# Unrolling the group loop of a six-layer kernel and moving its expert, mask and softplus links

## The diff under test

The group loop of the sync, tensor, scalar and vector programs becomes a Python loop, so the groups are written one behind the other (GpSimd keeps its loop). In the expert stage the hidden projections come first on TensorE, with two HID banks (4 and 1) in place of three. The z projection moves behind the shared experts' output, and dt_low, B/C and the first half of dt move behind the last expert. On ScalarE the SiLUs move behind the fourth Relu. The second half of dt and the split of dt into Relu and Abs move to the start of the attention s1 of the same group. GpSimd waits for `m_yz` before the first x0 mask and for VectorE's masks before the first s1 mask. Fillers (`keep_clock`) are added and shortened, and the rounding of the last layer's weights moves behind the first state-space stage.

```diff
-        MXC, MZ = [ps[:, i, :] for i in (5, 0)], [ps[:, i, :] for i in (6, 7)]
-        MLOW, MBC, MDT = ps[:, 1, :], ps[:, 3, :], [ps[:, i, :] for i in (1, 3)]
+        MXC, MZ = [ps[:, i, :] for i in (5, 0)], [ps[:, i, :] for i in (5, 0)]
+        MLOW, MBC, MDT = ps[:, 5, :], ps[:, 0, :], [ps[:, i, :] for i in (5, 0)]
...
-        HID, EOUT, LOGITS = S, [PT, MS, ps[:, 2, :]], ps[:, 3, :]
+        HID, EOUT, LOGITS = [ps[:, 4, :], P], [PT, MS, ps[:, 2, :]], ps[:, 3, :]
...
-            with eng.Fori(0, GROUPS - 1) as g:
+            for g in range(GROUPS - 1):
...
+                    pe.wait_ge(m_silu, g * 4 + j + 1)
                     nc.tensor.matmul(MZ[j], W("w_z")[:, j * 128:(j + 1) * 128], x_pad[:, :, TAPS - 1:TAPS - 1 + LEN],
                                      start=True, stop=True).then_inc(m_proj, 1)
 
             def project_dt_low(g):
 
                 w_dtlow = W("w_dtlow").rearrange("p (j r) -> p j r", j=HALVES)
-                pe.wait_ge(m_silu, g * 4 + 2)
+                pe.wait_ge(m_silu, g * 4 + 3)
...
+                pe.wait_ge(m_silu, g * 4 + 4)
...
+                    if before is not None and n in (F_ADD, F_NORM):
+                        keep_clock(MS, 2)
+                keep_clock(MS, 1)
...
+                    elif k >= 1 and following is not None and chain != ["x0"]:
+                        pe.wait_ge(m_abs, following * 2 + k)
...
-                keep_clock(IDLE, 1)
+                if following is not None and chain != ["x0"]:
+                    project_dt(following, 1)
+                else:
+                    keep_clock(IDLE, 1, TOK // 2)
...
-                    if i >= NE:
-                        pe.wait_ge(f_r, g * n + i - NE + 1)
-                    nc.tensor.matmul(HID[i % NE], w1[i], xT[:, :], start=True, stop=True).then_inc(f_h, 1)
+                    if i >= NHID:
+                        pe.wait_ge(f_r, g * n + i - NHID + 1)
+                    nc.tensor.matmul(HID[i % NHID], w1[i], xT[:, :], start=True, stop=True).then_inc(f_h, 1)
 
                 pe.wait_ge(xT_ready[1], g * SG + SG)
                 for s in range(SG):
                     mm = nc.tensor.matmul(LOGITS[:, s * EXPERTS:(s + 1) * EXPERTS], xT[:, s * 128:(s + 1) * 128], W("w_router"),
                                           start=True, stop=True)
                 mm.then_inc(f_rt, 1)
-                if following is not None:
-                    project_z(following)
-                hidden(0)
-                if following is not None:
-                    pe.wait_ge(m_silu, following * 4 + 2)
-                hidden(1)
-                hidden(2)
-                if following is not None:
-                    project_dt_low(following)
-                    pe.wait_ge(f_sub, g + 1)
-                    project_bc(following)
-
+                for i in range(NHID + SHARED):
+                    hidden(i)
...
-                if following is not None:
-                    pe.wait_ge(m_silu, following * 4 + 4)
                 bank = tiles(EOUT[(SHARED - 1) % NE])
                 for s in range(SG):
                     for i in range(SHARED):
                         mm = nc.tensor.matmul(bank[:, s, :], act_sq[i][:, s * 128:(s + 1) * 128], w2[i],
                                               start=(i == 0), stop=(i == SHARED - 1))
                 mm.then_inc(f_o, 1)
-                hidden(NE)
+                if following is not None:
+                    project_z(following)
...
-                    if following is not None and i in DT:
-                        project_dt(following, DT.index(i))
-                keep_clock(IDLE, 5)
+                if following is not None:
+                    project_dt_low(following)
+                    project_bc(following)
+                    project_dt(following, 0)
+                else:
+                    keep_clock(IDLE, 5)
...
-            pe.wait_ge(fixed_ready, 1)
-            with pe.Fori(0, GROUPS - 1) as g:
+            for g in range(GROUPS - 1):
...
+                early_dt = following is not None and chain != ["x0"]
+                if early_dt:
+                    split_dt(following, 0)
                 take_qkv(0)
+                if early_dt:
+                    split_dt(following, 1)
...
-                    nc.scalar.activation(act_r[i % NE][:, :], HID[i % NE], ACT.Relu).then_inc(f_r, 1)
-
-                if following is not None:
-                    for j in range(HALVES):
-                        silu_x(following, j)
-                    silu_of_z(following)
+                    nc.scalar.activation(act_r[i % NE][:, :], HID[i % NHID], ACT.Relu).then_inc(f_r, 1)
+
                 act.wait_ge(f_sub, g + 1)
                 nc.scalar.activation(g_e[:, :, :], g_e[:, :, :], ACT.Exp).then_inc(f_e, 1)
                 for i in range(n):
                     relu(i)
-                    if following is not None and i == NE - 1:
-                        copy_xdbl(following)
-                    if following is not None and i in ABS:
-                        split_dt(following, ABS.index(i))
-                rstd_seed(2, g, PAIRS)
+                    if following is not None and i == NHID + SHARED - 1:
+                        for j in range(HALVES):
+                            silu_x(following, j)
+                        silu_of_z(following)
+                rstd_seed(2, g, PAIRS, 0)
+                if following is not None:
+                    copy_dt_low(following)
+                rstd_seed(2, g, PAIRS, 1)
+                if following is not None:
+                    copy_bc(following)
...
-                if before is None:
-                    fixed_tiles()
...
+                if before is None:
+                    scaled_biases()
...
+            rounded_weights()
+            for g in range(GROUPS - 1):
...
+                    if i == 0 and a == "x0":
+                        pool.wait_ge(m_yz, g * PAIRS + PAIRS)
+                    if i == 0 and a == "s1":
+                        pool.wait_ge(at[a, "km0"], g * (QUADS // 2) + QUADS // 2)
...
```

More of the change, by code:

```diff
@@ L67 @@
 }
-NE = 3
+NE, NHID = 3, 2
 NS, NP, NT = 3, 4, 2
@@ L218, in build @@
         conv_w_ready, neg_a_ready, exp_a_ready = sem("conv_w_ready"), sem("neg_a_ready"), sem("exp_a_ready")
-        zeroed, v_cleared, rounded, fixed_ready = (sem(n) for n in ("zeroed", "v_cleared", "rounded", "fixed_ready"))
+        zeroed, v_cleared, rounded, fixed_ready, bq_ready = (
+            sem(n) for n in ("zeroed", "v_cleared", "rounded", "fixed_ready", "bq_ready"))
         x_tok_in, x_pad_in, ctx_in, out_done, out_free = (
@@ L256, in build @@
         SPREAD, DECAY, INPUT, SCAN = (1, 3), 0, (1, 4), 4
-        DT, ABS = (3, 4), (6, 7)
         SOFTPLUS_EXP, SOFTPLUS_LOG = (4, 8), (12, 16)
@@ L401, in spread_bc, with keep_clock @@
                 nc.tensor.matmul(MBB, sel[:, n:n + 1].to_broadcast([PARTS * 2 * STATE, 128]), bc[:, :], start=True, stop=True).then_inc(m_bb, 1)
-            def keep_clock(bank, n):
+            def keep_clock(bank, n, cols=TOK):
                 for _ in range(n):
-                    nc.tensor.matmul(bank, ident, W("w1")[:, 0:TOK], start=True, stop=True)
+                    nc.tensor.matmul(bank[:, 0:cols], ident, W("w1")[:, 0:cols], start=True, stop=True)
             def ffn_hidden(g, f):
@@ L414, in ffn_out @@
             def ffn_out(g):
+                pe.wait_ge(fixed_ready, 1)
                 pe.wait_ge(q_fp8, g * FFN_TILES + FFN_TILES)
@@ L480, in mamba @@
                     mm.then_inc(proj[0], 1)
-                keep_clock(IDLE, 3)
+                keep_clock(IDLE, 4)
             def attention(chain, g, following=None):
@@ L682, in _, with rstd_seed @@
         def _(act):
-            def rstd_seed(l, g, parts=1):
-                for p in range(parts):
+            def rstd_seed(l, g, parts=1, only=None):
+                for p in range(parts) if only is None else (only,):
                     seqs = slice(p * SG // parts, (p + 1) * SG // parts)
@@ L711, in split_dt, with copy_dt_low, copy_bc @@
                 nc.scalar.activation(sp[:, j, :], MDT[j], ACT.Abs, bias=W("b_dt")[:, j:j + 1]).then_inc(m_abs, 1)
-            def copy_xdbl(g):
+            def copy_dt_low(g):
                 act.wait_ge(m_xdbl, g * 2 + 1)
                 nc.scalar.copy(dt_low[:, :], MLOW[0:DT_RANK, :]).then_inc(m_dtlow, 1)
+            def copy_bc(g):
                 act.wait_ge(m_xdbl, g * 2 + 2)
@@ L793, in mamba @@
                                              scale=0.5 if ATTN[a]["own"] else 1.0).then_inc(bias_in, 1)
-                rstd_seed(0, g, PAIRS)
             def attention(chain, g, following=None):
@@ L892, in group @@
             def group(g, following=None):
+                rstd_seed(0, g, PAIRS)
                 attention(["x0"], g)
@@ L906, in _ @@
             silu_of_z(0)
-            copy_xdbl(0)
+            copy_dt_low(0)
+            copy_bc(0)
             for j in range(HALVES):
@@ L914, in _ @@
             mamba(0)
```

(13 more changed lines are left out.)

## The program it belongs to

```python
def reference(x, ctx_512, ...):
    # _L0_attn_ref: a selective state-space layer ("mamba")
    xc, z = split(x @ W_in.T); xconv = silu(conv4(xc) + conv_b)
    dt_low, Bp, Cp = split(xconv @ W_x.T)            # 64, 16, 16
    dt = softplus(dt_low @ W_dt.T + b_dt)
    h = exp(dt * A) * h + dt * B * xconv; y = (h * C).sum(n) # scan over time, 16 states
    out = ((y + xconv * Dp) * silu(z)) @ W_out.T
    # _L0_xattn_ref: attention to ctx_512 (120 keys, 16 heads of 8), with biases
    # _L0_ffn_ref: shared MLP + softmax router, top 2 of 8 experts
    moe = shared(x) + sum(gate_e * (relu(x @ w1_e.T) ** 2 @ w2_e.T) for the top 2)
    # _L1_attn_ref: self-attention (128 keys) + x;  _L1_xattn_ref: attention to ctx_512
    # _L1_ffn_ref: 128 -> 512 -> 128 with hidden values rounded to fp8 and output to fp16
    x = _layernorm(x + layer(x))                     # for each of the six
    return x
```

## Where the time went without the edit

| | before |
|---|---|
| median of three runs | 934.11 us |
| the profiled execution's own time | 933.52 us |
| its span | 931.7 us |
| TensorE matmul busy | 781.8 us, 84% |
| TensorE weight load busy | 424.6 us, 46% |
| VectorE busy | 728.4 us, 78% |
| ScalarE busy | 516.1 us, 55% |
| GpSimd busy | 386.7 us, 42% |
| mean granted TensorE clock, share of full | 0.943 |
| VectorE product d_bx, 128x512, mean of one | 668 ns |
| chain that ended last | PE 43%, DVE 32%, issue 14%, ACT 7%, POOL 2% |

### One profiled run, no edit

One profiled execution on the slowest core, in us unless ns is written; L12 is line 12 of the kernel. 1 busy time (PEld: TensorE's weight loads), 2 busy tenths in 40 slices (PEclk: granted clock), 3 DMA queues, 4 the chain that ended last, 5 costly groups with the idle time before them and its releaser, 6 DMA issues.

```text
span 931.7 us, 15980 instructions
## 1 busy us (share of the span) xinstructions
PE 781.8 (84%) x4386; PEld 424.6 (46%) x4386; DVE 728.4 (78%) x1714; ACT 516.1 (55%) x2196; POOL 386.7 (42%) x279
## 2 busy tenths in 40 slices
PE   6666999899877799999876689989987779799975
PEld 2222555566423354656522256556642325455642
DVE  0899674799899775689999957479999977677871
ACT  3542565499543195379843247549864318328861
POOL 2377313544175341364156631245417544145410
PEclk9799999999898799999999889999999889899985
DMA  5221000001021100000112100000102100000000
GB/s 214 77 73 45 12 1 2 1 1 52 12 75 50 38 1 2 2 1 1 52 49 77 34 15 2 2 1 1 51 5 76 57 12 1 1 1 1 2 1 11
DMA packets 12175, 26.02 MB, mean 28 GB/s; under 512 B 1520, under 2 KB 1904, under 8 KB 11952
## 3 DMA queue, kind: packets, MB, share of 16 engines
q1 hardware_dynamic: 12080, 24.91, 8.4%
HBM read 23.73 MB, written 1.18 MB: 27 GB/s over the span
## 4 chain that ended last, share of the span: by engine, by line
PE 43%; DVE 32%; issue 14%; ACT 7%; POOL 2%; DVEq 1%; POOLq 0%; ACTq 0%
DVE h L1014 12%; PE ps L512 10%; PE ps L523 6%; DVE d_bx L1006 5%; ACT prob L807 4%; PE ps L536 4%; PE ps L604 4%; PE ps L359 2%; PE ps L641 2%; DVE prob_T L1093 2%; PE ps L440 2%; DVE res L1217 1%; PE ps L430 1%; DVE k_exp L1079 1%; DVE n_max L1085 1%
## 5 line engine op out<-in xcount | busy, mean ns | idle before, releaser
L807 ACT ACTIVATE prob<-ps,n_max 128x120 f32<-128x120 f32 (+1 forms) x768 | 268.3, 389 | 23.3 <-DVE n_max L1085 23.3
L1281 POOL TENSOR_TENSOR k_exp<-k_T,const_w 128x960 f32<-128x960 f32 (+1 forms) x92 | 170.9, 1879 | 160.8 <-ACT k_T L756 93.1
L1270 POOL TENSOR_TENSOR hc<-h,c_s 128x512 f32<-128x512 f32 x124 | 157.0, 1268 | 165.5 <-DVE h L1014 165.5
L512 PE MATMUL ps<-k_exp,q_T 128*128 128x480 f32 (+1 forms) x384 | 195.0, 592 | 5.2 <-DVE k_exp L1079 4.8
L807 ACT ACTIVATION_READ_ACCUMULATOR prob<-ps,n_max 128x1 f32 x768 | 179.2, 233 | 0.0
L1085 DVE TENSOR_REDUCE n_max<-ps 128x4 f32<-128x480 f32 (+1 forms) x192 | 127.8, 666 | 46.1 <-PE ps L512 43.6
L742 ACT ACTIVATE ps<-dt,neg_a 128x508 f32<-128x508 f32 x128 | 87.7, 687 | 133.8 <-DVE h L1014 133.1
L1014 DVE TENSOR_TENSOR_SCAN h<-ps,d_bx 128x512 f32<-128x512 f32 x128 | 154.7, 1216 | 0.0
L440 PE MATMUL ps<-hc,const_w 128*128 128x512 f32 x248 | 134.6, 668 | 14.2 <-POOL hc L1270 14.0
L523 PEld LDWEIGHTS ps<-const_w,prob 128*120 128x120 f32 (+1 forms) x768 | 87.8, 138 | 117.4 <-ACT prob L807 79.5
L1093 DVE COPY prob_T<-ps 120x512 f32<-120x512 f32 (+1 forms) x192 | 130.8, 681 | 10.3 <-PE ps L523 6.2
(11 more groups left out here) (148 smaller groups left out, 1038.8 us busy)
## 6 DMA issues: line engine op xcount, KB each, us to landing
c_s<-c_rows SPq DMA_DIRECT2D x64, 256.0 KB, 3.2
rest_w<-rest_w_dram SPq DMA_DIRECT2D x1, 2761.0 KB, 11.3
x_pad<-x_pad_dram SPq DMA_DIRECT2D x4, 262.0 KB, 3.1
x<-x_tok_dram SPq DMA_DIRECT2D x4, 256.0 KB, 2.9
out_dram<-x SPq DMA_DIRECT2D x4, 256.0 KB, 2.1
mamba_w<-mamba_w_dram SPq DMA_DIRECT2D x1, 818.0 KB, 4.6
u<-conv_rep_dram SPq DMA_DIRECT2D x1, 512.0 KB, 5.4
ctx_T<-ctx_T_dram SPq DMA_DIRECT2D x4, 120.0 KB, 2.7
```

The source lines that it names most:

```text
L512: nc.tensor.matmul(S[k % NS][:, 0:HQ * keys], q_T[:, s * LEN:(s + 1) * LEN], k_exp[s % 2][:, q * HQ:(q + 1) * HQ, 0:keys], start=True, sto ...
L807: ex = nc.scalar.activation(prob[k % NP][:, h_, 0:keys], S[k % NS][:, h_ * keys:(h_ + 1) * keys], ACT.Exp, bias=n_max[k % NP][:, h_:h_ + 1 ...
L1270: nc.gpsimd.tensor_tensor(hc[i % (2 * NM)][:, :], h[n % NM][:, j, :], c_s[n % NCS][:, :], ALU.mult).then_inc(m_hc, 1)
L1281: nc.gpsimd.tensor_tensor(*masked_k(s, half, 2, ATTN[a]["keys"]), ALU.mult).then_inc(at[a, "km"], 1)
```

## Timing with the edit

Change in run time: -3.5%.

The changed kernel takes 900.83 us (median of four runs, 897.59 to 905.00) beside 934.01 before (four runs, 933.78 to 934.53): a ratio of 0.9646, 95% interval 0.9604 to 0.9689. That is 33 us less. The forecast was 912 us, range 904 to 922, so the direction was right and the size was not: 22 us were forecast.

The account below looks back on a forecast made before the run. It took the kernel as stages with different limits, TensorE being the chain in the expert stage. Terms of 15, 4, 3 and 1 to 2 us made about 23, less 1 for overlap: 912 us, range 904 to 922.

Parts of the forecast that it names:

- Expert stage: Expert stage, TensorE's chain: Exp, Relus and shared output start earlier, less a 1 to 3 us bubble; 15 us over three groups.
- The fear: Expert stage: ScalarE's SiLUs and table loads behind two HID banks starve TensorE by 8 us a group; slower: 0.03.
- 8 and 2 us a group: Slower case: 8 from TensorE starved in expert stage, 2 from dt splits holding up scores; 938 us, chance of slower 0.03.
- Jump of the loops: Loop boundary: ScalarE copies xT some 1.8 us late, taken as the jump back; two jumps, 4 us.
- Masks of s1: Attention s1: VectorE and GpSimd taking turns saves about 1 us, less 0.2 for dt's split; 3 us over four groups.
- State-space ends: Weight rounding off the first stage's end and GpSimd off the state-space ends: 1 to 2 us.
- The fillers lie in TensorE's gaps and cost nothing: TensorE's gaps: the fillers lie there and cost nothing, with no gain counted for them.

## Review

### Why the prediction was right in direction and 11 us short

The main cause of the measured 33 us, shown: the new order in the expert stage, put alone into the old kernel, gives 15 us (916.97 beside 931.92). The rest comes from GpSimd and VectorE no longer colliding (alone 5.5 us: 926.45 beside 931.92), from the fillers, matmuls without use that keep TensorE busy (putting the old ones back into the changed kernel costs 7.6 us: 908.47 beside 900.83), and from written-out loops (alone 2.7 us: 929.23 beside 931.92). These are medians of 4 to 15 runs, and the changed kernel's own runs lie 7 us apart, so each is good to 2 or 3 us. They add up to 31; no single one of them explains the result. (Groups are counted from 0 where they have a number, so the third group is group 2.)

The miss sits in one place. The expert stages gave 15.8 us where 15 were forecast, and the attentions s1 and x1 3.6 where 3 were. But the ends of the state-space stages (7.0 us), the way from there to attention x0 (1.6) and attention x0 itself (6.5) gave 15.1 us together, where the forecast had 4 for the loops' jumps and 1 to 2 for the ends.

**Expert stage, forecast 15 us: right.** The reasons were that ScalarE's table loads and SiLUs kept Relu and Exp waiting, that dt_low, B/C and dt stood on TensorE's chain, and that they would fit under VectorE's tail. The stage fell from 31.94 to 26.94 us in groups 0 to 2, and the order alone did it. The fear that two hidden banks and the block of SiLUs would starve TensorE by 8 us a group did not come true: the chain has one table load (1.28 us) and one SiLU (0.69) on it. The price put on that fear was also added up wrongly: 8 and 2 us a group over three groups, against the 22 us of forecast gains, give 942 us and not 938.

**Jump of the loops, forecast 4 us: right in kind, somewhat large.** With the loops written out alone, ScalarE copied xT 0.48 us behind the start of TensorE's turn in the third group and not 2.22, and the kernel gained 2.7 us. The Trainium skill, Runtime: NRT & Kernel Launch, section Instruction fetch mechanics, says that a taken branch whose target is outside the prefetched pages stalls the engine for a fetch; the trace agrees in that this pause has no releaser ("3.36 <-issue") and goes with the loop, but no run here shows a fetch under it.

**Masks of s1, forecast 3 us with the split of dt against it: right.** The two masks fell from 2.99 to 1.29 us beside a GpSimd that waits, and the stages s1 and x1 lost 3.6 us in the four groups.

**State-space ends, forecast 1 to 2 us in all with the rounding: this step failed.** From the last scan to the output projection it measured 7.0 us. The forecast gave the rounding of weights and the collision with GpSimd one figure together, with no row behind it. In fact VectorE's casts of 1.76 and 1.80 us were 0.42 and 0.21 us of work behind a busy GpSimd: with nothing but GpSimd's waits added the first stage's end went from 6.03 to 3.09 us with the casts left in place. In the later groups VectorE's product of y with silu(z) did not end before GpSimd's second mask did, so the stretch was 4.7 us at granted clocks from 0.68 to 0.86 in the kernel before, and 3.4 in the changed kernel, with GpSimd out of the way and the clock at 0.88 to 0.90. With GpSimd's waits alone it was 4.33 in the two groups where the clock was 0.50 and 0.59 over those sums, and 3.19 in the one where it was 0.91. Two links were needed for one gain.

The Trainium skill, SBUF — State Buffer, section Who interferes with whom, says that VectorE shares one pair of SBUF ports with GpSimd, that an instruction with two SBUF inputs, or a copy or cast in a two-port mode, is blocked wholly while a GpSimd instruction that reads SBUF holds them, and that one with at most one SBUF input outside those modes is not. The trace agrees: VectorE's product with silu(z) (sp<-sp,silu_z, both in SBUF) took 0.79 and even 1.61 us beside a mask, its sum just before (sp<-sp,ps, one in PSUM) took 0.41 in the same place, and the one-partition cast took 1.80 beside the mask and 0.21 without.

**"The fillers lie in TensorE's gaps and cost nothing": the step that failed most.** It judged them by cost and forgot what they buy, so their term in the sum was nothing, and they measured 7.6 us in the changed kernel. At the end of each state-space stage TensorE waits for the other engines (3.40 us for GpSimd before its last six sums of y in the fourth group before), and its clock is then granted at half (1.2 in place of 2.4 GHz) for a stretch of the next work. That stretch fell on the last sums of y (granted clock 0.68 there in that group before, 0.90 after) and on the first scores of x0: four scores took 3.29 us at half clock and 1.77 at full.

In the profiled executions, putting the old fillers back costs 6.0 us in the x0 stages and 1.9 at the state-space ends; of the 6.0 some 1.6 us are an estimate for the longer filler ahead of the scores, from 0.4 us in the one stage that kept its full clock, times four. The x0 stages of groups 1 and 2 measured 41.7 us after, 42.7 and 45.0 before.

Yet the added fillers alone in the old kernel gave nothing (934.42 beside 931.92, slower if anything): there GpSimd's masks hid the sums, the x0 stage of the third group still ran at a granted clock of 0.96 and took 44.85 us, and what the x0 stages gained (2.2 us) was lost at a lower clock in s1 and x1 (2.1 us). Whether the loop's pause feeds that half-clock stretch stays open: with the loops alone written out the stage ran at 1.00 in 41.54 us, but two kernels that kept the loop, one with only GpSimd's waits and one with only the expert order, ran it at 1.00 as well (42.58 and 42.90 us). The Trainium skill, TensorE: Matmul & The Clock Gate, section What's actually happening, says that an idle array falls to half rate and activity releases it; the trace agrees with the direction.

### What to carry to other kernels

Price a slow instruction of VectorE against the same shape elsewhere in the profile before blaming its own work: if it ends together with a GpSimd instruction, suspect that it waited for that one, and try a semaphore wait on GpSimd. Such a wait is cheap when GpSimd's result is needed later, but not always free: here the masks moved back cost 0.45 us a group on the way to attention x0, against 1.3 us won before it. Look at the granted clock of the stretch that follows each idle time of TensorE, since a filler can be worth more by what it does to the next stage than by what it takes in this one, and keep one that stands just ahead of needed work short. When several links act on one stretch, the gain of each alone can be small or nothing and together larger, so take links out of the new kernel as well as putting them into the old one.

### What the runs showed of the hardware that was not expected

- A cast of 1x128 elements took 1.80 us beside a GpSimd product over SBUF and 0.21 without it; the product of 128x256 from SBUF took 0.42, 0.79 or 1.61 us according to how much of GpSimd's mask was left.
- The clock moves from run to run of one and the same kernel: four runs of the changed kernel took 897.59, 899.63, 902.03 and 905.00 us at mean granted clocks of 0.964, 0.961, 0.955 and 0.950, while the kernel before stayed within 0.8 us beside them. It moves too, though: fifteen other runs of it spread from 929.76 us at 0.952 to 934.48 at 0.928.
- Where the half-clock stretch falls differs between kernels in stages that they have in common: the stretch of s1 and x1 took 74.61 us at a granted clock of 1.00 in group 1 before, and 75.63 at 0.95 with only fillers added elsewhere.
